# A windowed-attention block with a depthwise convolution on eight cores: halo buffer by channel part, early first border copies, unrolled bands, matrices waited for by part

### What does this kernel compute?

```python
V, QK = conv1x1(x, Wv, bv), conv1x1(x, Wqk, bqk)
# windows of 64 pixels of the rolled image:
attn = softmax(q * SCALE @ k.T + bias + MASK)
out  = attn @ v                                        # rolled back
conv = depthwise5x5(reflect_pad(V), Wdw) + bdw
x = x + conv1x1(conv + out, Wp, bp)                    # x enters through LayerNorm over channels
t = tokens(x)
t = t + ffn(layernorm(t))                              # fp8e5 operands, fp16 sums, 96 -> 384 -> 96
```

### Which lines change?

- `area` is divided into one region for each part of 24 channels. The buffers of the steps are placed in it so that the region of part 0 holds only attention buffers, and the regions of parts 1 to 3 hold the residual tiles that are stored last. `copy_borders` copies one part, and waits only for the stores whose tiles lie in its region; there are eight store semaphores for two.
- Part 0 is copied within the last step of the band before, on both queues; parts 1 to 3 at the start of the band.
- The convolution has seven PSUM banks for six, and five groups ahead for four. The seventh bank, 3, is the one that the first k of the band sits in, so its first use waits for `s_qk0_e`, the end of ScalarE's first q and k copies.
- The last quarter of the convolution matrices is loaded behind all units of x of the first band, and TensorE waits for the matrices by part.
- The loop over the first two bands is unrolled. The statistics buffer is no longer in three copies.

```diff
 def over_bands(eng, body):
-    with eng.Fori(0, PLAIN - 1) as band:
-        body(band, False, False)
-    body(PLAIN - 1, False, True)
-    body(PLAIN, True, None)
+    for band in range(PLAIN + 1):
+        body(band, band == PLAIN, None if band == PLAIN else band == PLAIN - 1)
...
-CONV_BANKS = 4, 5, 6, 7, 0, 1
-OPEN = 4
+CONV_BANKS = 4, 5, 6, 7, 0, 1, 3
+OPEN = 5
...
-def copy_borders(eng, w, wrap):
-    for k in range(2):
-        eng.wait_ge(s_st[k], 16 * UN // 2)
-    for c0 in range(0, C, CHUNK):
-        for to, of, parts, down, side in halo_copies(w):
-            def copy(row, source, rows):
-                eng.dma_start(view(area, ROW * row + NB * c0, parts, (ROW, rows), (1, NB * CHUNK), at=to),
...
+def copy_borders(eng, w, chunk, wrap):
+    if chunk == 0:
+        eng.wait_ge(s_ve, units_of(wrap))
+    for stored in ((), (9, 10), (11, 12, 13, 14), (15,))[chunk]:
+        eng.wait_ge(s_st[stored % STORES], 16 * UN // STORES)
+    for to, of, parts, down, side in halo_copies(w):
+        def copy(row, source, rows):
+            eng.dma_start(view(area, REGION * chunk + PART * row, parts, (PART, rows), (1, PART), at=to),
...
 # SyncE, setup
-    c, n = PIECE * (u - XIN_RING), PIECE
-    if c < C:
-        sp.dma_start(conv_own[:, c:c + n, :], own[:, c:c + n, :]).then_inc(s_mats, 16)
-        sp.dma_start(conv_halo[:, c:c + n, :], halo[:, c:c + n, :]).then_inc(s_mats, 16)
+    if PIECE * (u - XIN_RING) < C - CHUNK:
+        load_piece(PIECE * (u - XIN_RING))
+for c in range(C - CHUNK, C, PIECE):
+    load_piece(c)
 sp.wait_ge(s_setup_done, 1)
+copy_borders(sp, 0, 0, False)
 def body(band, wrap, nxt):
-    sp.wait_ge(s_ve, units_of(wrap))
-    copy_borders(sp, 0, wrap)
+    for chunk in range(1, C // CHUNK):
+        copy_borders(sp, 0, chunk, wrap)
...
+        if nxt is not None and n == last_step(nxt) - 1:
+            copy_borders(sp, 0, 0, nxt)
         if store is not None:
...
 # TensorE, from_own(g)
+    for chunk in range(C // CHUNK):
+        if c0 <= CHUNK * chunk <= c0 + n:
+            pe.wait_ge(s_mats[chunk], 16 * 2 * CHUNK // PIECE)
     if g == 3:
         pe.wait_ge(s_o16, UN)
-    if g >= 6:
-        pe.wait_ge(s_ce, g - 5)
+    if g == 6:
+        pe.wait_ge(s_qk0_e, 1)
+    if g >= 7:
+        pe.wait_ge(s_ce, g - 6)
...
-pe.wait_ge(s_mats, 16 * 2 * C // PIECE)
 for g in range(len(groups) + OPEN):
...
 # ScalarE
+copy_borders(act, 1, 0, False)
 def body(band, wrap, nxt):
-    act.wait_ge(s_ve, units_of(wrap))
-    copy_borders(act, 1, wrap)
+    for chunk in range(1, C // CHUNK):
+        copy_borders(act, 1, chunk, wrap)
     act.wait_ge(s_qk0, 1)
     copy(q_s, ps[0:C, qk_bank(0), :], SCALE)
     store_k(qk_bank(0) + 1).then_inc(s_qk0_e, 1)
...
             store_values(u, bank, nxt)
+        if nxt is not None and n == last_step(nxt) - 1:
+            copy_borders(act, 1, 0, nxt)
```

More of the change, by code:

```diff
@@ L37 @@
 PAD = 32
-AREA, KEPT = 9792, 5680
+AREA, KEPT = 10040, 5680
 KEY_RUNS = ((1, 2, 6, 2, 4), (0, 0, 2, 2, 8), (0, 0, 2, 0, 2), (1, 2, 6, 0, 2), (0, 6, 8, 0, 8), (1, 2, 6, 4, 8))
@@ L42 @@
 CHUNK = 24
+PART = CHUNK * NB
+REGION = PART * (WROWS + 1)
 XIN_RING, XN_RING, T_RING = 6, 4, 7
+STORES = 8
 LAG = 2
@@ L78, in build @@
         table = sb("table", [128, 4, HEADS, 64])
-        stats = sb("stats", [128, 3, 12, 6])
+        stats = sb("stats", [128, 12, 6])
         meanvar = sb("meanvar", [128, 3, 12, 2])
@@ L108, in build, with region, flat_tile @@
         q_s = keep(512)[0:C, :]
[L110 to L113, removed]
+        def region(k, last=None):
+            a = k * REGION
+            b = AREA if last else a + REGION
+            return cutter(area[:, a:b], b - a)
+        def flat_tile(cut):
+            return cut(4 * C).rearrange("p (t c) -> p t c", t=4)
+        cut = region(0)
         p_s = cut(768).rearrange("p (a h j m) -> p a h j m", a=2, h=HEADS, j=2)
@@ L116, in build @@
         o_s = cut(384).rearrange("p (j c) -> p j c", j=4)
+        rowmax, rden = cut(12), cut(12)
+        cut = region(1)
+        xn = [flat_tile(cut) for _ in range(XN_RING - 1)]
+        xn.append(flat_tile(keep))
+        t_slots = {k: flat_tile(cut) for k in (2, 3)}
+        cut = region(2)
+        t_slots |= {k: flat_tile(cut) for k in (4, 5, 6)}
+        y16 = [cut(768, F16).rearrange("p (j n) -> p j n", j=3)]
+        cut = region(3, True)
+        t_slots |= {k: flat_tile(cut) for k in (0, 1)}
+        t_ring = [t_slots[k] for k in range(T_RING)]
+        y16.append(cut(768, F16).rearrange("p (j n) -> p j n", j=3))
         ht = [cut(256, F16)[0:C, :] for _ in range(2)]
-        y16 = [cut(768, F16).rearrange("p (j n) -> p j n", j=3) for _ in range(2)]
         z8 = [cut(384, F8).rearrange("p (j n) -> p j n", j=3) for _ in range(2)]
         o16 = cut(192, F16).rearrange("p (t c) -> p t c", t=4)
-        rowmax, rden = cut(12), cut(12)
-        tc = cut(384).rearrange("p (t c) -> p t c", t=4)
+        tc = flat_tile(cut)
         zt_s = cut(512)[0:C + 1, :]
@@ L126, in build @@
               for h in h16]
-        at = [(XN_RING - 1 + T_RING) * 4 * C]
+        at = [2 * REGION]
         def early(n):
@@ L152, in build @@
         psh = ps[:, 7, 0:256].bitcast(F16)
-        s_positions, s_ident, s_mats = sem("s_positions"), sem("s_identity"), sem("s_matrices")
+        s_positions, s_ident = sem("s_positions"), sem("s_identity")
+        s_mats = [sem(f"s_matrices{k}") for k in range(C // CHUNK)]
         s_wv, s_weights, s_setup_link, s_setup_done = sem("s_wv"), sem("s_weights"), sem("s_setup_link"), sem("s_setup_done")
@@ L186, in build @@
             "z16", "z8", "ffn2", "o16", "o16_biased", "out_ready"))
-        s_st = [sem(f"s_stored{k}") for k in range(2)]
-        counted = range(s_zt_row.num, s_st[1].num + 1)
+        s_st = [sem(f"s_stored{k}") for k in range(STORES)]
+        counted = range(s_zt_row.num, s_st[-1].num + 1)
         block = ctx.enter_context(nc.Block())
         def over_bands(eng, body):
-            with eng.Fori(0, PLAIN - 1) as band:
-                body(band, False, False)
-            body(PLAIN - 1, False, True)
-            body(PLAIN, True, None)
+            for band in range(PLAIN + 1):
+                body(band, band == PLAIN, None if band == PLAIN else band == PLAIN - 1)
         def meet(eng, name):
@@ L301, in border_copies @@
             return 20 if wrap else 14
-        def copy_borders(eng, w, wrap):
-            for k in range(2):
-                eng.wait_ge(s_st[k], 16 * UN // 2)
-            for c0 in range(0, C, CHUNK):
-                for to, of, parts, down, side in halo_copies(w):
-                    def copy(row, source, rows):
-                        eng.dma_start(view(area, ROW * row + NB * c0, parts, (ROW, rows), (1, NB * CHUNK), at=to),
[L312 to L316, removed]
+        def copy_borders(eng, w, chunk, wrap):
[6 more added lines that the diff above has]
+                    eng.dma_start(view(area, REGION * chunk + PART * row, parts, (PART, rows), (1, PART), at=to),
+                                  view(v_own, PAD + ROW * source + PART * chunk + side, parts, (ROW, rows), (1, PART), at=of)
+                                  ).then_inc(s_halo[chunk], 16)
+                copy(0, 1 + down, WROWS if wrap and down == 1 else rows_of(wrap))
+                if wrap and down == 1:
+                    copy(WROWS, 0, 1)
         def conv_tile(n):
@@ L324, in _ @@
         def _(sp):
-            for k in range(2):
-                sp.sem_inc(s_st[k], 16 * UN // 2)
+            for k in range(STORES):
+                sp.sem_inc(s_st[k], 16 * UN // STORES)
             def flat(t):
@@ L340, in _, with load_piece @@
             sp.dma_start(wm1_s, wm1).then_inc(s_positions, 16)
+            def load_piece(c):
+                for dst, src in ((conv_own, own), (conv_halo, halo)):
+                    sp.dma_start(dst[:, c:c + PIECE, :], src[:, c:c + PIECE, :]).then_inc(s_mats[c // CHUNK], 16)
             load_x(0, 0, False)
@@ L380, in body @@
                             done = load - T_RING
-                            sp.wait_ge(s_st[done % 2], 16 * (done // 2 + 1))
+                            sp.wait_ge(s_st[done % STORES], 16 * (done // STORES + 1))
                         sp.dma_start(flat(t_ring[load % T_RING]), xw[band * UN + load]).then_inc(s_xres[load % 2], 16)
@@ L389, in body @@
                         loaded += 1
+                    if nxt is not None and n == last_step(nxt) - 1:
+                        copy_borders(sp, 0, 0, nxt)
                     if store is not None:
                         sp.wait_ge(s_ob, store + 1)
-                        sp.dma_start(out[band * UN + store], flat(t_ring[store % T_RING])).then_inc(s_st[store % 2], 16)
+                        sp.dma_start(out[band * UN + store], flat(t_ring[store % T_RING])).then_inc(s_st[store % STORES], 16)
             over_bands(sp, body)
-            for k in range(2):
-                sp.wait_ge(s_st[k], 16 * UN // 2)
```

(14 more changed lines are left out.)

### What did one profiled run look like?

The page is one execution under the profiler, slowest core; times in us unless marked ns, Lnnn a source line. Parts: engine busy times, 40 slices in busy tenths (PEclk is TensorE's granted clock), DMA queues, the critical chain, the costliest instruction groups (busy, mean ns, idle before and its releaser), DMA issues. The chain is left out here.

```text
span 960.9 us, 34745 instructions; the slowest of 8 cores (945.6 to 960.9 us)
## 1 busy us (share of the span) xinstructions
PE 790.8 (82%) x13931; PEld 614.1 (64%) x13931; DVE 683.1 (71%) x2384; ACT 609.9 (63%) x1265; POOL 571.1 (59%) x506
## 2 busy tenths in 40 slices
PE   6578889999866888999875988999877777799984
PEld 4457666777655766777654866677655665577762
DVE  4461579999970468999981468999985134578886
ACT  3571378888670177989772067898867005688874
POOL 3230157888870047888882045888886002579997
PEclk9779999999997989999988979999979897889996
DMA  6875211222214421122113321122222520001111
GB/s 169 225 234 124 78 50 37 60 68 69 68 35 105 79 72 52 52 60 68 60 50 90 81 75 52 52 68 60 68 68 64 122 52 18 27 27 52 52 51 50
DMA packets 49316, 70.62 MB, mean 73 GB/s; under 512 B 7360, under 2 KB 46984, under 8 KB 49152
## 3 DMA queue, kind: packets, MB, share of 16 engines
q1 hardware_dynamic: 43681, 61.26, 23.1%
q10 hardware_dynamic: 5472, 7.11, 3.0%
HBM read 41.55 MB, written 12.58 MB: 56 GB/s over the span
## 5 line engine op out<-in xcount | busy, mean ns | idle before, releaser
L678 ACT ACTIVATE kept<-ps 64x256 f32<-64x256 f32 (+3 forms) x384 | 187.9, 489 | 204.1 <-issue 119.8
L678 ACT ACTIVATE area<-ps 128x384 f32<-128x384 f32 (+4 forms) x450 | 221.7, 552 | 100.2 <-PE ps L668 51.6
L1030 POOL TENSOR_TENSOR small<-small,power 128x4 f32<-128x4 f32 (+4 forms) x98 | 136.6, 1394 | 75.7 <-DVE small L845 73.5
L1062 POOL TENSOR_TENSOR area<-area 128x768 f32<-128x768 f32 x64 | 94.1, 1470 | 90.1 <-DVE area L967 89.8
L931 DVE COPY v_own<-ps 128x476 f32<-128x476 f32 (+2 forms) x58 | 37.9, 657 | 129.2 <-PE ps L533 129.2
L1015 DVE TENSOR_SCALAR area<-area,cols 128x512 f16<-128x512 f16 x192 | 112.7, 638 | 2.7 <-ACT area L678 2.3
L1086 POOL CAST area<-area 128x1536 fp8e5<-128x1536 f16 x64 | 96.5, 1508 | 27.2 <-DVE area L1015 27.1
L960 DVE TENSOR_TENSOR area<-ps,table 128x384 f32<-128x384 f32 x144 | 66.1, 504 | 57.3 <-PE ps L497 54.6
L412 PE MATMUL ps<-wv_s,win 97*64 97x96 f32 x1428 | 84.8, 267 | 23.6 <-ACT win L678 20.3
L589 PEld LDWEIGHTS ps<-kept,area 128*64 128x64 f32 x1536 | 69.0, 144 | 43.1 <-issue 39.2
L412 PEld LDWEIGHTS ps<-wv_s,win 97*64 97x64 f32 x1428 | 70.7, 150 | 39.3 <-issue 28.1
(11 more groups left out here) (84 smaller groups left out, 1616.4 us busy)
## 6 DMA issues: line engine op xcount, KB each, us to landing
kept<-in_xr SPq DMA_DIRECT2D x93, 192.0 KB, 2.9
area<-in_xw SPq DMA_DIRECT2D x64, 192.0 KB, 2.6
out<-area SPq DMA_DIRECT2D x64, 192.0 KB, 1.9
conv_own<-in_own SPq DMA_DIRECT2D x16, 384.0 KB, 7.4
area<-v_own SPq DMA_DIRECT2D x40, 102.0 KB
area<-v_own ACTq DMA_DIRECT2D x40, 102.0 KB
conv_halo<-in_halo SPq DMA_DIRECT2D x16, 192.0 KB, 8.3
area<-v_own SPq DMA_DIRECT2D x60, 25.5 KB
```

The costliest lines, as they stand in the source:

```text
L678: return nc.scalar.activation(o, i, ACT.Copy, scale=scale)
L1030: gp.tensor_tensor(small[:, k, 2, lo:hi], small[:, k, 1, lo:hi], power[:, lo:hi], ALU.pow).then_inc(s_rl, 1)
L1062: gp.tensor_tensor(pp, pp, rowmax.unsqueeze(2).broadcast_to([128, 12, 64]), ALU.subtract).then_inc(s_sub, 1)
```

### What were the times without the change?

| | before |
|---|---|
| median of 3 runs | 960.84 us (960.55 to 962.6) |
| the profiled execution: its time / its span on the slowest core | 962.68 us / 960.9 us |
| spans of the eight cores | 945.6 to 960.9 us |
| PE, DVE, ACT, POOL busy | 82%, 71%, 63%, 59% |
| convolution stages, first own-tap to last border-tap matmul | 77.5 to 108.2, 295.6 to 330.3, (third not read), 743.7 to 789.7 us |

### Faster or slower?

Slower: a run takes 6.6% more time than it did.

The change made the kernel slower: 1025.55 us against 961.72 us (medians of 4 runs each), a ratio of 1.0658 with a 95% interval of 1.0631 to 1.0685. The profiled execution has a span of 1022.2 us on its slowest core, against 960.9 us before.

What follows compares the result with a forecast made beforehand. The prediction took TensorE's wait for ScalarE's q and k copies, behind all border copies, to bound the convolutions. Terms 13 + 16 + 20 - 4 gave +45 us, so 1006 us, 984 to 1022 in 8 of 10 cases.

Steps and rivals of the forecast that it cites:

- The mechanism: Convolution: TensorE does six own groups and one border group, then stands until ScalarE has copied q and k.
- That rest: First band, behind the wait: 54 own and 89 border channels left, about 21 us with group starts and slow first groups.
- the sum: Whole kernel: changes in the four bands' convolutions and in setup, 13 + 16 + 20 - 4 = +45 us.
- First band's convolution: First band: q and k copied at 100.1 us, 21 us of work behind, end at 121 instead of 108.2: +13 us.
- Second and third band: Their convolutions: ScalarE starts 6 us early, through at 315 to 320 us; +6 to +11 each, say +8.
- Last band: Its convolution: issuing starts no earlier, q and k end at 782.7 us, end at 810 instead of 789.7: +20 us.
- Setup: Before the first band: later matrices let the last units of x come sooner, an estimated 4 us back.
- The forecast's way to a faster kernel: ScalarE issues copies at less than half the cost, ending the q and k wait early: about 945 us; chance of faster 0.05.
- a price taken into the forecast: Convolution, after TensorE's stand: slow first groups, 1.84 us for 28 matmuls, counted within the about 21 us behind the wait.

### Why the direction was foreseen and the size was not

**Main cause.** The change puts TensorE behind ScalarE's DMA issues, which makes the kernel 64 us slower. The seventh PSUM bank of the convolution's ring holds the first k of the band; TensorE may use it only when ScalarE has copied q and k, and in ScalarE's order those copies stand behind all border copies of the band. Issuing 28 of them takes 23.55 us (the first band; 37.55 us for 40 in the last), so TensorE stands 15.74, 15.44, 17.76 and 25.57 us in the four bands, 74.5 us in all, at its seventh own group. With the ring of seven put into the old kernel and nothing else, the time went from 961.0 to 1032.9 us; with the q and k copies moved ahead of the border copies in the changed kernel, it fell from 1025.55 to 954.14 us. Both sides of the cause are thus shown: the ring of seven with its wait makes the loss by itself, and the order of ScalarE's work alone takes it away.

**The mechanism** was foreseen: the forecast had it that TensorE does six own groups and one border group, stands until ScalarE is through, and then has the remaining 54 own and 89 border channels in front of it. So it went. That rest was put at 21 us; it took 21.8 us in the first band (96.7 to 118.5).

**The step that failed is the sum**, 45 us forecast against 64 us measured (961.72 to 1025.55); the range ended at 1022 us. Two of its terms failed: the second and third band together were put at 16 us and took 23 us, and the stretches of attention and feed-forward between the convolutions were put at nothing, without a reason, and took 7.9 us. Term by term, on the slowest cores of the two profiled executions, whose spans differ by 61.3 us:

- First band's convolution: forecast +13, measured +15.5 (32.0 to 47.5 us). The old trace's 21.96 us of issuing was taken over; the changed kernel's slowest core took 23.55, and the rest behind the wait 0.8 us more than forecast.
- Second and third band: forecast +6 to +11, "say +8" each, measured +10.5 and +12.5, together 7 us more than forecast. ScalarE was through 29.2 us after the last V in the second band, 6 us earlier than before the change (35.5 us), as foreseen; but the forecast allowed 25 to 30 us for this and the sum went by about the middle, with 22 to 27 us of issuing where the only row of a second band had 27.15. In the third band ScalarE was through after 29.0 us, and the second band's old end had been carried over to a convolution that was shorter to begin with (38.0 against 40.2 us).
- Last band: forecast +20, measured +19.9.
- Setup: forecast -4, an estimate for which no row was named, measured -5.1. The last V of the first band is ready at 71.0 instead of 76.1 us.
- Left out of the sum: the stretches between the convolutions were 3.2, 2.8 and 1.9 us longer on that core, 7.9 us. Over the eight cores the medians are only 2.1, 1.2 and 1.0 us longer, so part of it is the pick of the slowest core. The cause of the rest stays open. With the loop put back, the steps ahead of the second convolution took 185.3 us on the slowest core, as against 185.2, so the unrolled code is not needed for it. In the medians these stretches are also longer with the ring of seven alone in the old kernel (1.4, 1.9 and 0.8 us) and with the ring of six in the changed one (1.3, 1.5 and 1.6 us), so neither the seventh bank nor the rest of the change is needed for it either. Each of these is one execution, and a difference from one execution to the next is not excluded.

**Rivals.** The forecast's way to a faster kernel was that ScalarE might issue the border copies at less than half their old cost. It did not: 23.55 us for 28 is 0.84 us each (first band), 20.54 for 21 is 0.98 (second band), before 0.78 and 0.97. A page of the Trainium skill, "DMA: Bandwidth & Descriptors", section "Issuing engines are not separate DMA queues", says that the time to initiate a DMA "is usually small relative to the DMA itself". The trace of this kernel differs: ScalarE's seven copies of part 0, the first quarter of the border channels, take 6.45 us to issue in the second band, and the first border matmul that needs them, which waits for them to land, starts 12.7 us after the last V; half of that is issuing.

**What the rest of the change is worth.** With the ring of six put back and all else kept, the kernel takes 959.0 us, 0.9978 of before (0.9955 to 1.0001): some 2 us, hardly to be told from nothing, where about 10 were expected. Medians over the eight cores of one execution each tell where it goes. Setup is shorter by 4 us (last V of the first band at 73.3 instead of 77.5 us), and the stretches between the convolutions, 1.3, 1.5 and 1.6 us longer, give as much back. With part 0 copied early, in the last step of the band before, the first border matmul comes 12.0 instead of 13.8 us after the last V in the second band and 10.3 instead of 14.3 us in the third; yet the convolution ends after 37.1 instead of 36.7 us in the second, and after 36.9 instead of 38.4 us in the third. Two waits behind the early part 0 show on the slowest core of that kernel, second band:

```profile
300.55 0.49 ACT L710 ACTIVATE area<-ps 128x384 f16<-128x384 f32 x1 [6.45 <-issue]
...
301.19 1.90 PE L555 MATMUL ps<-v_own,conv_own 128*64 128x68 f32 x56 [3.00 <-ACT area L710]
304.13 1.05 PE L565 MATMUL ps<-area,conv_halo 64*64 64x68 f32 x28 [1.05 <-DMA area<-v_own]
...
313.64 1.70 PE L565 MATMUL ps<-area,conv_halo 64*64 64x68 f32 x28 [3.54 <-DMA area<-v_own]
```

The seven issues of part 0 now stand ahead of ScalarE's copy of the last output, and the fourth own group, which uses the bank that this copy empties, waits 3.00 us where it waited for nothing before: the main cause once more, in small. The first border group then waits 1.05 us, and the fourth, the first that needs part 1, waits 3.54 us: an early part 0 does not make part 1 quicker to issue. How much of the missing gain goes with each of these waits was not measured.

With seven banks and q and k ahead of the border copies, 954.14 us or 0.9922 (0.9896 to 0.9948), the ring and that order together pay: 5 us less than with six banks. Which of the two brings it, no run separates. The Trainium skill, "Perfetto Trace Analysis", section "Matmul Optimizations", advises to see that all eight PSUM banks are used. Here one bank more cost 72 us where it came alone, and went with a gain of 5 us where the copies that empty it came first in their engine's order: the measurement decides, and whether the bank costs the 72 us turns on that order.

### What carries over to other kernels?

Before a buffer that another engine must empty is added to a ring, look at what that engine has in front of the emptying in program order: DMA issues count as its work there, at about 0.8 to 1 us each in this kernel, though the profile doesn't count them as busy. A wait that cost nothing at the end of a stage can cost much in its middle: ScalarE was through with q and k hardly later than before in the first band (25.6 against 24.0 us after the last V) and 6 us earlier in the second; but TensorE came to need it at its seventh own group, with most of its work still ahead, and stood there for 15.74 and 15.44 us. When a first transfer is started early, look at once at what stands behind its issues, and at when the second lands.

### What did the runs show of the hardware that was not expected?

After a stand of some 15 us TensorE's clock is low. Windows of the changed kernel, first band, slowest core (stretch, its length, busy time of each engine, granted clock, DMA share, GB/s):

```profile
79.00:97.00 18.00, 1.31 (x33) 1.20 (x35) 0.65 (x1) 1.94 (x4) 0.00 (x0) 0.56 0.59 136
97.00:118.50 21.50, 21.48 (x572) 20.13 (x569) 7.75 (x12) 0.00 (x0) 0.00 (x0) 0.89 0.01 4
```

The clock is 0.56 on average while TensorE stands, near the lower of its two levels (1.2 of 2.4 GHz), and the first three groups after it took 1.86, 1.85 and 1.75 us instead of 1.05. This is about 2.3 us on top of that wait, a price taken into the forecast; what was not foreseen is that the second stretch moves almost no data (4 GB/s): the border copies had landed before TensorE went on, and from there it waited for none in this band. So parts 1 to 3 were hidden entirely, behind a wait of the change's own making.
